# Attention's packed score operands: replicated by the stores, loaded in 4 transfers a pair, projected two slots earlier

## The chip, the cores and the metric

One core of a Trainium2 chip. The metric is the device time of one execution in microseconds (us). TensorE, VectorE, ScalarE, GpSimd and SyncE are PE, DVE, ACT, POOL and SP in the profile; DMAs are issued by SP unless said otherwise.

## The reference

A decoder layer on x of (32, 128, 128) and a context of (32, 120, 128), float32: batch B = 32, D = 128, H = 16 heads of 8, FF = 512, 8 experts, 2 chosen for each token.

```python
x = _layernorm(x + _attn(x, x, x, sa..., True), ln1_g, ln1_b)
x = _layernorm(x + _attn(x, ctx, ctx, ca..., False), ln2_g, ln2_b)
x = _layernorm(x + _moe(x, ...), ln3_g, ln3_b)
```

`_attn` projects queries, keys and values with a bias, takes `softmax(Q K^T / sqrt(8))` for each head, weights the values with it, and applies `wo`. `True` is the causal mask.

## The kernel before, in words

**Three blocks.** The attention block (self and cross attention, and routing of the first 20 tiles of tokens) comes first, then the routing of the rest, then the experts with the last norm. The change touches the first alone.

**Units, slots and sub-slots.** A unit is one batch element of one kind, self (S) or cross (C): 64 units. `ORDER` puts S0 to S13 first (`AHEAD = 14`) and then two crosses, two selfs, and so on; when the selfs are used up, crosses follow each other. All engines walk the same hand-written list of slots: slot n works on unit n, from slot -10 to 69, and each has four sub-slots u = 0 to 3 (four heads each). In sub-slot (n, u) PE computes (`scores`, L570) the natural scores of unit n + 4 (`LEAD`; queries on the rows, L589, with the causal mask added for selfs by one matmul, L580), of which DVE takes the row maxima (`row_maximum`, L873), and the transposed scores of unit n (L596), which ACT turns into probabilities (L765); for selfs POOL then zeroes what is masked (L1020). Each kind of score has two banks of PSUM, so PE runs at most two sub-slots ahead of DVE and ACT.

**The packed operands.** Scores need float32 accuracy from bf16 matmuls, so queries and keys are split into three bf16 parts (0, 1, 2: first, remainder, rest), and the six products of parts that matter are summed by one matmul whose contraction runs over 8 dimensions x 6 slots. `k_pack` and `q_pack` hold them for two heads on 128 partitions: partition 8c + s for dimension c (16 of them, 2 heads) and slot s. Slots 6 and 7 of each eight are filled with ones (keys) and zeros (queries) at the start, 62 rows of a half of 64 take part in the natural scores, and rows 62 and 63 of a half take the negated row maximum in two parts (`shift_rows`, L464) before the transposed scores, which use 64 rows. The two halves of the partitions (`HALF = 64`) hold the even and the odd heads. The tiles are rings of 5 (`RING`), one place for each pair of units.

**How they get there.** A group is four units of one kind. For each, PE turns the source (L512), projects keys (L525) and queries (L536); ACT writes part 0, DVE the remainder, ACT part 1, POOL part 2 (L730 to L748, L908 to L917, L1032 to L1039). SP stores each part to DRAM (L437, L441) and loads it again in the packed layout: `pack(h)` (L445) waits until the ring's place is free (`t_done`) and the parts are stored, and issues 6 loads for the keys (L457) and 6 for the queries (L461), 16 partitions x 8 rows of 512 B (480 B for crosses) each.

```python
KEY_AT = {group: OPENS[group] - 8 for group in GROUPS}
QUERY_AT = {(kind, g): OPENS[kind, g] - 7 if kind == SELF else max(OPENS[kind, g] - 7, CLOSES[SELF, g] + 5) for kind, g in GROUPS}
PACK_AT = {h: max(QUERY_AT[kind, g] + 1, 2 * h - 2 * RING + 2) for h, (kind, g, _) in enumerate(HALF_GROUPS)}
```

`OPENS` and `CLOSES` are the first and the last slot of a group. Pair h is packed by SP in slot `PACK_AT[h]`, and PE needs it at the head of slot 2h - 4. SP's own list of a slot is at L476 to L500: stores of the keys' part 0, of the queries' three parts, the shift rows, the keys' parts 1 and 2, loads of inputs, then the pack.

**The value chain.** For each unit: `weighted_values` (PE, L601), `copy_rows` (ACT, L774), `turn_rows` (PE, L622), `normalised_heads` (DVE, L876), `turn_heads` (PE, L628), `copy_heads` (ACT, L779), `rows_out` (PE, L632), `add_residual` (DVE, L885), `row_stats`, `row_moments`; after each group the norm: `deviation` (POOL, L1041), `normalise` (ACT, L784), `gain` (POOL, L1059), and for selfs `turn_first` (PE, L562) and `copy_first` (ACT, L793), which give the cross queries' source. Two spare PSUM banks m0 and m1 take turns for sources, projections, shift rows and routers; `claim` (L507) waits until the last user has read. The routers' steps are put at fixed slots by the `route` functions (L641, L798, L929, L1074); POOL scatters the routed rows, one tile (two indirect DMAs) a slot in slots 48 to 59, then two tiles a slot in slots 60 to 63.

Of the kernel before, what the change touches and what calls it, by code (L numbers as in the profile page):

```python
# [49 lines left out]
AHEAD = 14  # L50
# [27 lines left out]
FIRST_SLOT, END_SLOT = -10, UNITS + 6  # L78
# [220 lines left out]
def attention(nc, ctx, t, x2_all, banks, tables, rows_dram, counts_first, counts_early, routed, keep_sem):  # L299
# [19 lines left out]
    src_t = [sb(f"src_t{i}", [D, NT]) for i in range(3)]  # L319
# [22 lines left out]
    parts_dram = lambda n: [nc.dram_tensor(f"{n}{i}", (D, PARTS, GB * KEYS[kind]), bf16, kind="Internal").ap() for i, (kind, g) in enumerate(GROUPS)]  # L342
    k_dram = parts_dram("k_dram")
    q_dram = [nc.dram_tensor(f"q_dram{i}", (D, PARTS, NT), bf16, kind="Internal").ap() for i in range(len(GROUPS))]
# [10 lines left out]
    k_ones, q_zeros = sem("k_ones"), sem("q_zeros")  # L355
# [69 lines left out]
    def _(sp):  # L425
# [11 lines left out]
        def store_keys(i, kind, part, ready):  # L437
            sp.wait_ge(ready, i + 1)
            sp.dma_start(k_dram[i][:, part], k_parts[i % 2][:, part, 0:GB * KEYS[kind]]).then_inc(k_stored[i % 2], 16)

        def store_queries(i, part, ready):  # L441
            sp.wait_ge(ready, i + 1)
            sp.dma_start(q_dram[i][:, part], q_parts[i % 2][:, part]).then_inc(q_stored[i % 2], 16)

        def pack(h):  # L445
# [10 lines left out]
            for s in range(SLOTS):  # L456
                sp.dma_start(k_pack[s:128:PITCH, r, :, 0:HB * keys],  # L457
                             k_dram[i].rearrange("(a c) s t -> c a s t", a=NP)[:, :, K_PARTS[s], cols(keys)]).then_inc(packed[r], 16)
            sp.wait_ge(q_stored[i % 2], 16 * PARTS * (i // 2 + 1))
            for s in range(SLOTS):  # L460
                sp.dma_start(q_pack[s:128:PITCH, r],  # L461
                             q_dram[i].rearrange("(a c) s t -> c a s t", a=NP)[:, :, Q_PARTS[s], cols(SQ)]).then_inc(packed[r], 16)
# [40 lines left out]
    def _(pe):  # L503
# [137 lines left out]
        def route(n, u):  # L641
# [921 lines left out]
```

## Time and profile before

| | us |
|---|---|
| median of 3 runs (848.2 to 850.23) | 850.02 |
| the profiled execution | 850.72 |
| its span, first to last instruction | 849.0 |
| mean granted clock of TensorE | 0.831 of 2.4 GHz |
| PE busy, matmuls | 563.0 (66%) |
| DVE busy | 376.5 (44%) |
| ACT busy | 357.1 (42%) |
| POOL busy | 377.7 (44%) |
| SP's DMA queue (q1) | 114232 packets, 69.19 MB |

The profile tells for each engine when it was busy and what ended its idle time ("<-"); in a table of stretches each line is one stretch of the span: from and to, its length, the busy time and the number of instructions of PE, PEld, DVE, ACT and POOL in it, the granted clock (1.00 is 2.4 GHz, 0.50 is 1.2 GHz), the DMA engines' busy share and GB/s. PEld is the loading of weights, which overlaps matmuls. Slot n begins with the first exponential of unit n on ACT; the slot boundaries used below are 55.3 (slot 0), 191.7 (slot 16), 256.5 (24), 321.2 (32), 385.7 (40), 454.5 (48), 552.1 (60), and the last exponential ends at 576.8.

### The profile page before, as it was taken

To read this page: it belongs to the slowest core of one execution; us is meant where nothing else is said; L and a number is where in the kernel's file an instruction comes from. 1 tells how busy PE (TensorE), PEld (TensorE's weight loads), DVE (VectorE), ACT (ScalarE), POOL (GpSimd) and SP (SyncE) were. 2 spreads that over 40 slices of the span, in tenths; PEclk is the share of its full clock that TensorE was granted. 3 is DMA by queue.
4 is the path that set the end of the run, shared out by engine and by line. 5 is a ranking of instruction groups with operands and counts; after the bars stand their busy time and mean duration, and the time that the engine had idled before them with its cause. 6 is when DMAs were issued, how large, how long until landed. Compare 5 with 4: busy or idle time off the path is not lost. (4 is left out here: it accounts for less than half of the span.)

```text
span 849.0 us, 18245 instructions
## 1 busy us (share of the span) xinstructions
PE 563.0 (66%) x6064; PEld 409.7 (48%) x6065; DVE 376.5 (44%) x1088; ACT 357.1 (42%) x805; POOL 377.7 (44%) x522
## 2 busy tenths in 40 slices
PE   2655863766865865876785584762302999999872
PEld 1233541543543643643653453641301899999730
DVE  4434532553553553453565443731610344444345
ACT  2124542663562572573474353642201444444323
POOL 6116452634244254254054454365172355555536
PEclk9978887997897797797798766895555999999987
DMA  5332223122323323323313413010832445545362
GB/s 138 97 102 71 70 75 105 39 93 77 87 71 88 85 71 92 87 67 92 80 49 99 109 52 101 25 41 13 178 97 63 138 141 139 143 140 140 90 214 87
DMA packets 118849, 79.52 MB, mean 94 GB/s; under 512 B 30232, under 2 KB 108312, under 8 KB 118776
## 3 DMA queue, kind: packets, MB, share of 16 engines
q1 hardware_dynamic: 114232, 69.19, 30.3%
q0 software_dynamic: 4544, 9.38, 3.2%
q8 instruction: 43, 0.70, 0.4%
q14 instruction: 30, 0.25, 0.1%
HBM read 52.14 MB, written 25.85 MB: 92 GB/s over the span
## 5 line engine op out<-in xcount | busy, mean ns | idle before, releaser
L873 DVE TENSOR_REDUCE row_max<-bank 128x4 f32<-128x512 f32 (+1 forms) x256 | 170.9, 669 | 260.4 <-PE bank L589 259.7
L765 ACT ACTIVATE probs<-bank 128x512 f32<-128x512 f32 (+1 forms) x256 | 149.8, 597 | 240.8 <-PE bank L596 239.7
L589 PE MATMUL bank<-k_pack,q_pack 62*128 62x120 bf16 (+1 forms) x1024 | 109.1, 240 | 59.9 <-DMA q_pack<-q_dram 59.9
L1020 POOL TENSOR_SCALAR_AFFINE_SELECT probs<-probs 128x512 f32<-128x512 f32 x128 | 80.3, 636 | 140.4 <-ACT probs L765 140.1
L589 PEld LDWEIGHTS bank<-k_pack,q_pack 62*128 62x128 bf16 x1024 | 67.1, 105 | 127.6 <-DMA q_pack<-q_dram 61.4
L1491 POOL DMA_INDIRECT result_dram<-result,where x78 | 74.7, 957 | 83.8 <-DVE result L1436 62.5
L596 PE MATMUL bank<-q_pack,k_pack 64*120 64x128 bf16 (+1 forms) x1024 | 107.4, 246 | 0.0
L1400 ACT ACTIVATE hidden<-bank,b_all 128x256 f32<-128x256 f32 x156 | 64.8, 471 | 77.2 <-PE bank L1354 76.5
L580 PE MATMUL bank<-mask,ident_b 128*128 128x512 bf16 x128 | 55.6, 434 | 52.7 <-DMA q_pack<-q_dram 52.2
L1364 PEld LDWEIGHTS bank<-w_all,hidden 128*128 128x128 f32 x624 | 75.6, 192 | 2.0
L1364 PE MATMUL bank<-w_all,hidden 128*128 x624 | 75.8, 275 | 0.0
L1354 PE MATMUL bank<-x_t,w 128*128 128x256 f32 x312 | 75.4, 385 | 0.0
L596 PEld LDWEIGHTS bank<-q_pack,k_pack 64*120 64x120 bf16 (+1 forms) x1024 | 71.0, 129 | 1.5 <-ACT probs L765 0.6
L1354 PEld LDWEIGHTS bank<-x_t,w 128*128 128x128 f32 x312 | 57.4, 194 | 6.4
L625 PE MATMUL bank<-ident,values 128*128 128x128 f32 x128 | 30.3, 321 | 41.9 <-ACT values L777 41.9
L1028 POOL CAST max_parts<-row_max 128x32 bf16<-128x32 f32 x32 | 6.7, 209 | 102.2 <-DVE row_max L873 102.2
L618 PE MATMUL bank<-probs,v_ext_cross 120*32 120x128 f32 x1024 | 45.2, 332 | 10.3 <-DVE summed_self L893 6.2
L618 PE MATMUL bank<-probs,v_ext_self 128*32 128x128 f32 x1024 | 41.1, 310 | 15.7 <-DVE summed_cross L893 6.4
L580 PEld LDWEIGHTS bank<-mask,ident_b 128*128 128x128 bf16 x128 | 12.9, 101 | 70.1 <-DMA q_pack<-q_dram 39.7
L1344 PE MATMUL bank<-ident,x_rows 128*128 128x128 f32 x78 | 15.5, 282 | 45.1 <-DMA x_rows<-rows_dram 45.1
L618 PEld LDWEIGHTS bank<-probs,v_ext_cross 120*32 120x32 f32 x1024 | 34.7, 132 | 17.1 <-ACT probs L765 13.6
L618 PEld LDWEIGHTS bank<-probs,v_ext_self 128*32 128x32 f32 x1024 | 31.4, 123 | 21.6 <-issue 13.6
(295 smaller groups left out, 967.2 us busy)
## 6 DMA issues: line engine op xcount, KB each, us to landing
q_pack<-q_dram SPq DMA_DIRECT2D x192, 64.0 KB, 2.3
w<-in_L_xattn_e_w SPq DMA_DIRECT2D x39, 256.0 KB, 2.7
q_dram<-q_parts SPq DMA_DIRECT2D x48, 128.0 KB, 1.8
k_pack<-k_dram SPq DMA_DIRECT2D x96, 64.0 KB, 2.3
k_pack<-k_dram SPq DMA_DIRECT2D x96, 60.0 KB, 2.4
x_rows<-rows_dram SPq DMA_DIRECT2D x39, 130.0 KB
f_y<-result_dram SPq DMA_DIRECT2D x16, 256.0 KB, 6.2
k_dram<-k_parts SPq DMA_DIRECT2D x24, 128.0 KB, 1.7
```

What stands on the lines that cost most here:

```text
L580: nc.tensor.matmul(bank[:], ident_b[:], mask[:].rearrange("p h k -> p (h k)"), start=True, stop=False)
L589: mm = nc.tensor.matmul(bank[:, i * keys_n:(i + 1) * keys_n], q_pack[r0:r0 + ROWS, r_n, a, j_n * SQ:(j_n + 1) * SQ], k_pack[r0:r0 + ROWS, ...
L596: mm = nc.tensor.matmul(t_bank[u % 2][0:keys, i * SQ:(i + 1) * SQ], k_pack[r0:r0 + HALF, r, a, j * keys:(j + 1) * keys], q_pack[r0:r0 + HA ...
L618: mm = nc.tensor.matmul(o_bank[k % 2][32 * j:32 * j + 32, SQ * side:SQ * (side + 1)], flat[:, at:at + 32], probs[0:keys, k % 2, PROB_SLOT[ ...
L625: mm = nc.tensor.transpose(o_bank[k % 2][:, 256 + 128 * side:384 + 128 * side], values[:, k % 2, side], ident[:])
L765: nc.scalar.activation(probs[0:keys, n % 2, 4 * u:4 * u + 4].rearrange("p h q -> p (h q)"), t_bank[u % 2][0:keys, :], ACT.Exp, scale=SCORE ...
L873: v.tensor_reduce(row_max[:, h % 2, j, NAT_SIDE[u], 4 * (u // 2):4 * (u // 2) + 4], n_bank[u % 2][:, 0:4 * keys].rearrange("p (h k) -> p h ...
L1020: gp.affine_select(out=p, in_=p, compare_op=ALU.is_ge, fill=0.0, base=0, pattern=[[0, 4], [1, SQ]], channel_multiplier=-1).then_inc(select ...
L1354: nc.tensor.matmul(hb[2 * i + c // 2][:, c % 2 * BLK:(c % 2 + 1) * BLK], w1[i][:, c * 128:(c + 1) * 128], xt[i][:], start=True, stop=True) ...
L1364: mm = nc.tensor.matmul(yb[i][:, a * D:(a + 1) * D], hid[i][:, c, a * 128:(a + 1) * 128], w2[:, bass.ds(e, 1), c, :].rearrange("p a d -> p ...
L1400: nc.scalar.activation(hid[i][:, c, :], hb[2 * i + c // 2][:, c % 2 * BLK:(c % 2 + 1) * BLK], ACT.Gelu, bias=b1[:, bass.ds(e, 1), c]).then ...
L1491: nc.gpsimd.indirect_dma_start(result_dram, bass.IndirectOffsetOnAxis(ap=where[r][:, a:a + 1], axis=0), res[r][:, a, :], None).then_inc(pl ...
```

## The change

The stores write each part as many times as the six slots hold it (part 0 three times, part 1 twice, part 2 once), so that DRAM holds the packed order, dimension by slot; a pack is then two loads for the keys and two for the queries, 48 partitions x 8 rows of 512 B each. Rows 48 and 49 of each half take the shift. The zeros of `q_pack` go; the ones of `k_pack` are written on partitions 32 to 63 and 96 to 127 only, in two memsets for each place of the ring. Key projections move from two slots after the source's turn to one, all three move one to two slots earlier before the group opens, `AHEAD` becomes 16, the first slot is -11, and there are four source tiles. The store of the queries' part 2 moves behind the shift rows and the keys' stores in SP's list. In the value chain PE weights values in sub-slot 2 instead of 1, turns the rows at the head of the next slot, and does `rows_out` one sub-slot later; ACT and DVE follow. The first router moves 3 slots later, and its scatters go two tiles a slot into slots 50 to 55.

```diff
-Q_PARTS = (0, 1, 2, 0, 1, 0)
-K_PARTS = (0, 0, 0, 1, 1, 2)
 SLOTS = 6
-PITCH = 8
+KEY_SLOTS = (slice(0, 3), slice(3, 6, 2), slice(4, 5))
+QUERY_SLOTS = (slice(2, 5), slice(0, 6, 5), slice(1, 2))
 HALF = 64
-ROWS = HALF - 2
+ROWS = SLOTS * HD
...
-AHEAD = 14
+AHEAD = 16
...
-TURN_AT = {group: OPENS[group] - 10 for group in GROUPS}
-KEY_AT = {group: OPENS[group] - 8 for group in GROUPS}
-QUERY_AT = {(kind, g): OPENS[kind, g] - 7 if kind == SELF else max(OPENS[kind, g] - 7, CLOSES[SELF, g] + 5) for kind, g in GROUPS}
+TURN_AT = {group: OPENS[group] - 11 for group in GROUPS}
+KEY_AT = {group: OPENS[group] - 10 for group in GROUPS}
+QUERY_AT = {(kind, g): OPENS[kind, g] - 9 if kind == SELF else max(OPENS[kind, g] - 9, CLOSES[SELF, g] + 5) for kind, g in GROUPS}
...
         def store_keys(i, kind, part, ready):
             sp.wait_ge(ready, i + 1)
-            sp.dma_start(k_dram[i][:, part], k_parts[i % 2][:, part, 0:GB * KEYS[kind]]).then_inc(k_stored[i % 2], 16)
+            dst, keys = k_dram[i][:, KEY_SLOTS[part], :], GB * KEYS[kind]
+            sp.dma_start(dst, k_parts[i % 2][:, part, 0:keys].unsqueeze(1).to_broadcast([D, PARTS - part, keys])).then_inc(k_stored[i % 2], 16)
...
-            for s in range(SLOTS):
-                sp.dma_start(q_pack[s:128:PITCH, r],
-                             q_dram[i].rearrange("(a c) s t -> c a s t", a=NP)[:, :, Q_PARTS[s], cols(SQ)]).then_inc(packed[r], 16)
+            for c in range(2):
+                sp.dma_start(q_pack[HALF * c:HALF * c + ROWS, r],
+                             q_dram[i].rearrange("(a c i) s t -> c (i s) a t", c=2, i=HD)[c, :, :, cols(SQ)]).then_inc(packed[r], 16)
...
             for i, kind, g in groups_at(QUERY_AT, n - 1):
                 store_queries(i, 0, q_first)
                 store_queries(i, 1, q_split)
-                store_queries(i, 2, q_last)
...
                 store_keys(i, kind, 2, k_last)
+            for i, kind, g in groups_at(QUERY_AT, n - 1):
+                store_queries(i, 2, q_last)
...
         def turn_source(i, kind, g):
-            claim(0)
+            claim(1)
...
-                    mm = nc.tensor.matmul(t_bank[u % 2][0:keys, i * SQ:(i + 1) * SQ], k_pack[r0:r0 + HALF, r, a, j * keys:(j + 1) * keys],
-                                          q_pack[r0:r0 + HALF, r, a, j * SQ:(j + 1) * SQ], start=True, stop=True)
+                    mm = nc.tensor.matmul(t_bank[u % 2][0:keys, i * SQ:(i + 1) * SQ], k_pack[r0:r0 + ROWS + SHIFT, r, a, j * keys:(j + 1) * keys],
+                                          q_pack[r0:r0 + ROWS + SHIFT, r, a, j * SQ:(j + 1) * SQ], start=True, stop=True)
...
             for u in range(NU):
                 scores(n, u)
                 if u == 0:
+                    if opened(n - 2):
+                        turn_rows(n - 2)
+                    if opened(n - 3):
+                        rows_out(n - 3)
                     for _, kind, g in closed_at(n - 5):
                         if kind == SELF:
                             turn_first(g)
                 if u == 1:
+                    if 0 <= (h := n // 2 + 1) < UNITS // 2 and n % 2 == 0:
+                        turn_shift(h)
+                if u == 2:
                     if opened(n - 2):
                         turn_heads(n - 2)
                     if opened(n - 1):
                         weighted_values(n - 1)
-                    if 0 <= (h := n // 2 + 1) < UNITS // 2 and n % 2 == 0:
-                        turn_shift(h)
-                if u == 2:
...
                 if u == 3:
-                    if opened(n - 1):
-                        turn_rows(n - 1)
-                    if opened(n - 2):
-                        rows_out(n - 2)
...
     @block.vector
         def ones(r):
-            v.memset(k_pack[:, r].rearrange("p a t -> p (a t)"), 1.0).then_inc(k_ones, 1)
+            for r0 in (32, 96):
+                v.memset(k_pack[r0:r0 + 32, r].rearrange("p a t -> p (a t)"), 1.0).then_inc(k_ones, 1)
...
             for u in range(NU):
+                if scored(n):
+                    row_maximum(n + LEAD, u)
                 if u == 0 and opened(n - 2):
                     normalised_heads(n - 2)
-                if scored(n):
-                    row_maximum(n + LEAD, u)
...
-                    if opened(n - 3):
-                        add_residual(n - 3)
                 if u == 1 and opened(n - 3):
+                    add_residual(n - 3)
...
     @block.gpsimd
-        for r in range(RING):
-            gp.memset(q_pack[:, r].rearrange("p a t -> p (a t)").bitcast(fp32), 0.0).then_inc(q_zeros, 1)
...
-            if 48 <= n < 48 + FIRST_TILES and u == 2:
-                first_router.scatter([n - 48])
+            if 50 <= n < 50 + FIRST_TILES // 2 and u in (1, 3):
+                first_router.scatter([2 * (n - 50) + u // 2])
```

`copy_heads` and `copy_rows` of ACT move from u = 2 to u = 3 of the slot; the key and query store and load functions change alike.

## Rows read from the trace of the kernel before

**Rows 1.** Stretches: start, slots 0-15, 16-39, one period, 40-47, 48-59, and after attention
```profile
0.00:55.30 55.30, 24.44 (x116) 10.82 (x117) 23.15 (x32) 8.52 (x15) 16.52 (x32) 0.95 0.39 111
55.30:191.70 136.40, 91.30 (x1213) 56.11 (x1213) 61.48 (x143) 66.65 (x144) 64.20 (x102) 0.86 0.27 78
191.70:385.70 194.00, 134.59 (x1841) 88.82 (x1840) 93.28 (x229) 99.49 (x220) 77.11 (x123) 0.84 0.30 82
256.50:321.20 64.70, 44.54 (x613) 29.32 (x612) 31.11 (x77) 32.96 (x74) 25.70 (x41) 0.84 0.30 82
385.70:454.50 68.80, 49.12 (x653) 34.96 (x652) 39.03 (x117) 35.87 (x82) 23.78 (x41) 0.82 0.27 72
454.50:552.10 97.60, 66.23 (x897) 49.57 (x892) 48.59 (x135) 47.67 (x110) 50.47 (x70) 0.73 0.28 75
...
576.80:849.00 272.20, 184.38 (x1144) 159.42 (x1142) 103.47 (x402) 86.16 (x208) 129.27 (x136) 0.82 0.45 123
```

**Rows 2.** Costliest groups of the page: the natural scores; last the idle time before them
```profile
L589 PE MATMUL bank<-k_pack,q_pack 62*128 62x120 bf16 (+1 forms) x1024 | 109.1, 240 | 59.9 <-DMA q_pack<-q_dram 59.9
L580 PE MATMUL bank<-mask,ident_b 128*128 128x512 bf16 x128 | 55.6, 434 | 52.7 <-DMA q_pack<-q_dram 52.2
```

**Rows 3.** PE's waits (us, times, longest) in the period, 256.5 to 321.2
```profile
PE bank L589 <- DMA q_pack<-q_dram: 7.5, 1, 7.5
PE bank L580 <- DMA q_pack<-q_dram: 5.1, 1, 5.1
PE bank L625 <- ACT values L777: 3.5, 6, 0.9
PE bank L618 <- DVE summed_cross L893: 1.7, 4, 0.8
PE bank L618 <- DVE summed_self L893: 1.4, 2, 1.1
```

**Rows 4.** PE's waits in slots 0 to 15 (two), 40 to 47, 48 to 59
```profile
PE bank L580 <- DMA q_pack<-q_dram: 14.6, 3, 6.8
PE bank L589 <- DMA q_pack<-q_dram: 12.9, 1, 12.9
...
PE bank L589 <- DMA q_pack<-q_dram: 11.0, 2, 6.0
...
PE bank L589 <- DMA q_pack<-q_dram: 14.5, 2, 8.6
```

**Rows 5.** SP's queue in order of time, around the stall that ends at 275.8
```profile
255.57 8.54 SPq L443 DMA_DIRECT2D q_dram<-q_parts  x3
...
265.62 4.61 SPq L457 DMA_DIRECT2D k_pack<-k_dram  x6
270.26 3.82 SPq L461 DMA_DIRECT2D q_pack<-q_dram  x6
```

**Rows 6.** DMA of the page: issues, KB each, us to landing; SP's queue, packets, MB, share
```profile
q_pack<-q_dram SPq DMA_DIRECT2D x192, 64.0 KB, 2.3
x_all<-in_x SPq DMA_DIRECT2D x8, 256.0 KB, 3.0
q1 hardware_dynamic: 114232, 69.19, 30.3%
```

**Rows 7.** Stretches: 31 us without a stall, and two that follow each other
```profile
222.00:253.00 31.00, 23.36 (x324) 15.05 (x324) 17.66 (x44) 21.78 (x49) 16.69 (x28) 1.00 0.23 68
...
461.30:468.80 7.50, 4.54 (x72) 2.78 (x71) 5.73 (x14) 5.26 (x12) 5.97 (x9) 1.00 0.36 106
468.80:475.70 6.90, 6.12 (x75) 4.71 (x75) 2.80 (x9) 2.83 (x9) 5.75 (x8) 0.53 0.32 102
```

**Rows 8.** The start: PE's second stall, and the ones of k_pack (min/median/max ns)
```profile
54.02 0.61 PE L580 MATMUL bank<-mask,ident_b 128*128 128x512 bf16 x1 [8.43 <-DMA q_pack<-q_dram]
L862 DVE MEMSET k_pack<- x5: 1765/1765/1765, 1.3 to 15.3; 128x2048 bf16 x5
```

**Rows 9.** POOL's scatters in order of time, in slot 60
```profile
558.04 0.97 POOL L295 DMA_INDIRECT rows_dram<-second_rows,second_slot  x1 [0.30 <-issue]
```

More of the change, by code:

```diff
@@ L318, in attention @@
     ctx_in = [sb(f"ctx_in{i}", [SK, GB, D]) for i in range(2)]
-    src_t = [sb(f"src_t{i}", [D, NT]) for i in range(3)]
+    src_t = [sb(f"src_t{i}", [D, NT]) for i in range(4)]
     x1_t = [sb(f"x1_t{i}", [D, NT]) for i in range(2)]
@@ L520, in turn_source @@
                 src = x2_all[:, GB * g + j, :] if kind == SELF else ctx_in[g % 2][:, j, :]
-                mm = nc.tensor.transpose(m0[:, j * keys:(j + 1) * keys], src, ident[0:keys, 0:keys])
+                mm = nc.tensor.transpose(m1[:, j * keys:(j + 1) * keys], src, ident[0:keys, 0:keys])
             mm.then_inc(src_done, 1)
-            free[0] = ((src_copied, i + 1),)
+            free[1] = ((src_copied, i + 1),)
         def project_keys(i, kind, g):
@@ L548, in project_values @@
             for j in range(GB):
-                mm = nc.tensor.matmul(m0[0:keys, j * D:(j + 1) * D], src_t[i % 3][:, j * keys:(j + 1) * keys], wv[kind][:], start=True, stop=True)
+                mm = nc.tensor.matmul(m0[0:keys, j * D:(j + 1) * D], src_t[i % 4][:, j * keys:(j + 1) * keys], wv[kind][:], start=True, stop=True)
             mm.then_inc(v_done, 1)
@@ L726, in copy_source @@
             act.wait_ge(src_done, i + 1)
-            wait(act, v_done, i - 2)
-            nc.scalar.activation(src_t[i % 3][:, cols], m0[:, cols], ACT.Copy).then_inc(src_copied, 1)
+            wait(act, v_done, i - 3)
+            nc.scalar.activation(src_t[i % 4][:, cols], m1[:, cols], ACT.Copy).then_inc(src_copied, 1)
         def keys_first(i, kind):
@@ L799, in route @@
             r1, r2 = first_router, second_router
-            if (n, u) in ((41, 1), (41, 3), (42, 1)):
-                r1.copy_turned(((41, 1), (41, 3), (42, 1)).index((n, u)))
-            if (n, u) == (43, 2):
+            if (n, u) in ((44, 1), (44, 3), (45, 1)):
+                r1.copy_turned(((44, 1), (44, 3), (45, 1)).index((n, u)))
+            if (n, u) == (46, 0):
                 r1.exp_logits()
-            if (n, u) == (45, 0):
+            if (n, u) == (48, 0):
                 r1.exp_gap()
-            if n in (43, 44, 45) and u in (1, 3):
-                r1.copy_rows(n - 43, u // 2)
+            if n in (46, 47, 48) and u in (1, 3):
+                r1.copy_rows(n - 46, u // 2)
             if (n, u) in ((57, 1), (57, 3)):
@@ L840, in _ @@
                 if u == 2:
-                    if opened(n - 2):
-                        copy_heads(n - 2)
-                    if opened(n - 1):
-                        copy_rows(n - 1)
                     for i, kind, g in groups_at(KEY_AT, n - 1):
@@ L849, in _ @@
                 if u == 3:
+                    if opened(n - 2):
+                        copy_heads(n - 2)
+                    if opened(n - 1):
+                        copy_rows(n - 1)
                     for i, kind, g in groups_at(QUERY_AT, n):
@@ L974, in _ @@
                         queries_rest(i, kind)
[L975 to L976 removed]
                 if u == 1 and opened(n - 3):
+                    add_residual(n - 3)
+                if u == 2 and opened(n - 3):
                     row_stats(n - 3)
[L979 removed]
+                if u == 3 and opened(n - 3):
                     row_moments(n - 3)
```

58 lines of the change are left out of this document (28 added, 30 removed).

## The prediction

> **What bounds the kernel now.** I read the stretches first [rows 1], cut at slot boundaries. Attention takes 576.8 us of the span of 849.0, the start of it 55.3; routing and experts take 272.2, and nothing there is touched. In the steady part the order repeats every 8 slots; the period from 256.5 to 321.2 takes 64.7 us, 8.1 a slot. PE's matmuls are busy in 44.5 of them, DVE in 31.1, ACT in 33.0, POOL in 25.7, and the DMA engines are busy at 0.30. So no engine is full; what ends the idle time must tell. The page's costliest groups do [rows 2]: PE's natural scores stood idle 59.9 + 52.2 = 112.1 us because `q_pack` had not landed. These are 16 stalls, one for each group: 8.4 us before slot 0 [rows 8], 27.5 in slots 0 to 15, 11.0 in slots 40 to 47, 14.5 in slots 48 to 59 [rows 4], 12.6 in the period [rows 3] and so some 37.8 in the three periods of slots 16 to 39. That is 99 us; the 13 that remain are the first stall, the start's own chain.
>
> SP's queue shows why [rows 5]. The queries' last store ends at 264.1, then come the shift rows, 6 loads for keys at 265.6 and 6 for queries from 270.3 to 274.1, at 0.64 us each, and the last lands 2.3 us after its issue [rows 6], which is when PE resumes at 275.8. For the first pair of a group the pack is issued in slot OPENS - 6 and wanted at the head of slot OPENS - 4; the loads alone take 8.5 us of that.
>
> **The loads.** Twelve issues become four. The row nearest in size is the load of x, 256 KB in one transfer, which lands in 3.0 us where a load of 64 KB takes 2.3 [rows 6]. A load of 192 KB lies between: 2.3 to 3.0, I take 2.9. Its issue has 384 rows of 512 B instead of 128. Lower bound 0.6 us each, upper bound three times 0.64 = 1.9. I take 0.7: pack and landing then take 4 x 0.7 + 2.9 = 5.7 us, and with the upper bound 7.7 + 2.9 = 10.6.
>
> **Two slots earlier.** With `QUERY_AT` = OPENS - 9, both terms of `PACK_AT` give 2h - 8 for a group's first pair, and the ring gives the same for its second. Each pack is issued in slot 2h - 8 and wanted at 2h - 4. At 5.8 us a slot that is 23 us from the head of its slot. Off go the queries' third part in sub-slot 2 and its store, some 5 us, then 5.7 or 10.6. The stalls go entirely, with 7 us to spare even at the upper bound; each of the two edits would nearly do alone. The last cross group's QUERY_AT is 52 and its pack 53 for slot 56, three slots instead of one. Worth: the 99 us above.
>
> **The stores** write 6 copies instead of 3, three issues as before. In a pair of slots that adds 384 packets of 1 KB to about 1536 + 384; at 0.303 x 849 x 16 / 114232 = 36 ns a packet [rows 6], doubled for the size, 1.7 us on 16 engines. At a DMA share of 0.30 this lies beside other work; if the lead were lost it would cost that 1.7 a pair. The queries' third store is put behind the shift rows and the keys' third part: it waits for ACT's sub-slot 2 and POOL's sub-slot 3, less than a slot, inside the spare. SP queues nothing urgent behind it but the shift rows of the next pair, two slots later.
>
> **The clock.** In the period it is 0.84, so (1 - 0.84) / 0.5 = 0.32 of the time, 20.7 us, ran at 1.2 GHz, mostly behind the stalls; about 4 of these lie inside them. What low clock costs a slot: 75 PE instructions busy 6.12 us at 0.53 against 72 in 4.54 at 1.00 [rows 7], 82 ns against 63, a factor 1.3. So 16.7 us at 1.2 GHz become 12.9: -3.8 a period. In the other stages, with the shares of [rows 1]: 38 us low less 8 in stalls gives -6.9 in slots 0 to 15; 25 less 4 gives -4.8 in 40 to 47; 53 less 5 gives -11.0 in 48 to 59, of which I take half, since the clock falls there after a stretch with no DMA stall at all: PE busy 4.54 of 7.50, then 0.53 [rows 7].
>
> **The longer value chain.** PE waits for ACT's `values` 3.5 and for the residual sum 3.1 us a period [rows 3]. `turn_rows` still follows `copy_rows` by one sub-slot, but projections now sit between in many slots, and DVE's `add_residual` leaves sub-slot 0, where the keys' and queries' remainders are. Between nothing and all 6.6 I take half, -3.3. Added: `turn_shift` loses the weighted values ahead of it; after `turn_first`, on the same bank, it now waits for ACT's exponential and `copy_first`, about 1.3 us, once a group of selfs: +1.2 a period. Matmuls on 48 or 50 rows instead of 62 or 64 stream the same columns: nothing.
>
> **The start.** Five memsets of 1.77 us on DVE [rows 8] become ten, one per 32 partitions; the free size is unchanged, so I take the same duration each, at best half. Six stand before the first keys' remainder, four before the second group's. They eat what the short pack saves, so the first score stays near 28 us (bounds 24 to 33). The stall before slot 0 goes, the stage falls from 55.3 to 45. POOL's five memsets go, off the path.
>
> **POOL's scatters** now take two tiles a slot in 50 to 55: 4 x 1.27 = 5.1 us [rows 9], with the norm's and the split's share some 6.3 a slot. POOL bounds those six slots, 38 us; the other six of that stage take 6.1. In 60 to 63 its 16 scatters (20.3 of 24.7 us) bound before and after: nothing changes. The first router's links move with it and cost the same, as DVE's rows are the same.
>
> **The sum,** against the profiled execution. Start 45. Slots 0 to 15: 136.4 - 27.5 - 6.9 - 7 + 3 = 98. Period: 64.7 - 12.6 - 3.8 - 3.3 + 1.2 = 46.2, three times 138. Slots 40 to 47: 68.8 - 11.0 - 4.8 - 3.3 + 1.2 = 51. Slots 48 to 59: 97.6 - 14.5 - 5.5 - 3 = 74.6, held at 75 by POOL. Then 24.7 and 272.2. In all 703.9, and 1.7 around the span (850.72 - 849.0) make 705.6; the profiled run is 0.7 above the median, so 705 against 850.
>
> **Rivals.** (a) *Only the stalls go.* The value waits keep their distance of one sub-slot, and the clock keeps falling on short waits. For it: it did at 468.8 without a stall [rows 7]; PE still waits on two double-buffered kinds of scores. Against: through 31 us with no stall the clock stayed at 1.00, with PE's matmuls busy in 23.4 of them [rows 7]. Time: 850.7 - 99 = 752. Chance 0.15. The Trainium skill, TensorE: Matmul & The Clock Gate, A second HAM failure mode: psum-queue depth-cycling, says that frequent short idling between groups of matmuls can let the clock swing as long waits do; by that rule this rival would win, and the stretch before 468.8 shows one such fall, that from 222 to 253 none.
>
> (b) *The packs stay late.* SP works its list in order, and the pack stands behind the shift rows, the third parts and both `stored` waits. If replicated stores and loads take 10 us more than I say, about half the stalls remain, 49 us, and with them the clock: 752 + 49 = 801. Against: DMA share 0.30 and 7 us of spare. Chance 0.06.
>
> (c) *Slower than before: a load runs on few DMA engines.* A pack has 4 x 384 packets of 36 ns, 55.3 us of engine time; on 16 engines 3.5, on 3 engines 18.4. A pair of slots takes 16.2 now, so from 3 engines down the loads set the pace: with the stores, 20.7 x 32 = 662 for attention's pairs instead of 522, 990 in all. For it: nothing here has shown a transfer to 48 partitions. Against: 48 divides over 16 as 16 partitions did. Chance 0.04. The Trainium skill, DMA: Bandwidth & Descriptors, section on why a DMA increments its semaphore by 16, says that a transfer runs on the largest number of engines up to 16 that divides the slowest dimension of both sides, which gives 16 for 48; no row shown here can confirm it.
>
> (d) *The lead does not do what it says,* because the ring of 5 holds each pack until slot 2h - 8 ends rather than begins. Then 5.8 us of the spare go, and at the upper bound of the issue it is gone: single stalls of 1 to 3 us, 725. Chance 0.05.
>
> **Numbers.** Forecast 0.70: 705. If all value waits and all low clock return, 3 x 3.3 + 5.5 + 7 + 3 less and an earlier start give 675; the upper end reaches (a), 755. The range leaves out (b), (c) and a little of either tail. About 0.3%, 2.5 us, is what a measurement of this kernel can tell from no change. Faster by more than that: the forecast, (a), (b) and (d), 0.95; within 0.01; slower 0.04.
>
> **What would show it.** Right: no row "PE <- DMA q_pack" over 1 us after the start; a period of 8 slots at 45 to 48 us; granted clock above 0.95 in slots 16 to 39; SP's pack of four issues under 4 us; landing near 2.9. Wrong: issue near 1.9 us a load, landing above 5, a period at 52 with the clock at 0.85 (a), PE's first score after 33 us, or slots 50 to 55 longer than 6.5 us with PE waiting for POOL's `max_parts`.

## The result, and the profile after

The kernel after takes 776.83 us (median of 4 runs, 770.24 to 781.75), the kernel before beside it 849.11: ratio 0.9144 [0.9073, 0.9214], in brackets the 95% interval, here and below. The forecast was 705, its range 675 to 755. Direction right, gain half of what was forecast: 72 us instead of 145. The profiled execution took 775.84 us, its span is 774.1, its mean granted clock 0.824.

Stretches of the kernel after, columns as in [rows 1]: start, slots 0-15, 16-39, one period of 8 slots, 40-47, 48-59, 60-63, and after attention.

```profile
0.00:48.20 48.20, 30.41 (x118) 13.06 (x121) 32.86 (x37) 10.41 (x18) 13.09 (x28) 1.00 0.77 183
48.20:154.20 106.00, 84.12 (x1196) 52.96 (x1210) 61.34 (x143) 64.11 (x141) 67.22 (x108) 0.95 0.57 131
154.20:314.70 160.50, 129.99 (x1817) 86.75 (x1836) 92.50 (x227) 96.16 (x216) 75.32 (x120) 0.88 0.57 128
210.30:261.90 51.60, 41.49 (x611) 27.78 (x612) 30.93 (x77) 32.37 (x75) 25.83 (x42) 0.93 0.59 133
314.70:380.60 65.90, 54.97 (x648) 39.06 (x650) 35.65 (x97) 36.42 (x82) 25.40 (x43) 0.74 0.47 103
380.60:472.10 91.50, 74.26 (x893) 55.34 (x888) 50.05 (x150) 49.61 (x116) 45.09 (x66) 0.63 0.33 80
...
472.10:498.90 26.80, 19.71 (x218) 15.00 (x218) 8.76 (x40) 12.48 (x31) 18.13 (x22) 0.59 0.11 35
...
498.90:774.10 275.20, 185.77 (x1144) 160.87 (x1144) 103.37 (x402) 86.36 (x209) 129.26 (x136) 0.81 0.44 122
```

Attention ends at 498.9 instead of 576.8; the rest is 3.0 longer. The period fell from 64.7 to 51.6, not to 46.2; slots 60 to 63 took 26.8 instead of 24.7. The clock did not return: slots 40 to 47 went from 0.82 down to 0.74, slots 48 to 59 from 0.73 to 0.63, and PE's matmuls there are busy 74.3 us, where before it was 66.2 for the same work. Slots 48 to 59 are 6 us shorter although 14.5 us of stalls left them.

The page's groups of the natural scores, which answer to [rows 2], and its DMA rows, which answer to [rows 6].

```profile
L589 PE MATMUL bank<-k_pack,q_pack 48*128 48x128 bf16 (+1 forms) x1024 | 110.9, 241 | 12.9 <-issue 7.6
L580 PE MATMUL bank<-mask,ident_b 128*128 128x512 bf16 x90 | 37.8, 420 | 4.9 <-DMA q_pack<-q_dram 4.6
...
q1 hardware_dynamic: 122424, 81.56, 44.3%
...
q_pack<-q_dram SPq DMA_DIRECT2D x64, 192.0 KB, 4.8
k_pack<-k_dram SPq DMA_DIRECT2D x32, 192.0 KB, 4.1
```

The 112.1 us of waiting for `q_pack` are 4.6, one wait ahead of the first score. That score comes at 26.70, as this line of PE's timeline shows [rows 8]:

```profile
26.70 0.58 PE L580 MATMUL bank<-mask,ident_b 128*128 128x512 bf16 x1 [4.58 <-DMA q_pack<-q_dram]
```

The ones of `k_pack` are ten memsets now, in DVE's groups of the stretch up to 49:

```profile
L862 DVE MEMSET k_pack<- 32x2048 bf16 x10 | 17.6, 1765 | 5.5 <-issue 3.9 <-PEq L1552 1.2 <-ACT k_parts L733 0.5
```

SP's queue in the steady part, which answers to [rows 5]. A pack is now two lines of two issues.

```profile
189.91 0.96 SPq L456 DMA_DIRECT2D k_pack<-k_dram  x2
190.91 0.99 SPq L460 DMA_DIRECT2D q_pack<-q_dram  x2
```

PE's waits in the period, us, times and longest, which answer to [rows 3]:

```profile
PE bank L625 <- ACT values L776: 3.3, 5, 1.2
PE bank L618 <- DVE summed_self L893: 1.5, 3, 0.7
PE bank L557 <- ACT x_t L795: 1.4, 1, 1.4
...
PE bank L618 <- DVE summed_cross L893: 0.9, 2, 0.7
...
PE bank L557 <- POOL max_parts L1029: 0.9, 1, 0.9
```

The stalls of 12.6 us are gone. Two waits at L557 are new; this is `turn_shift`, and it waits for ACT's `copy_first` (`x_t`) and for POOL's split of the maxima (`max_parts`). In the whole execution they are 10.9 us (8 times) and 8.6 (7 times). In order of time, PE's timeline shows those for `x_t` in slots 16 to 44:

```profile
156.76 0.39 PE L557 MATMUL bank<-ident_b,max_parts 128*32 128x128 bf16 x2 [1.36 <-ACT x_t L795]
186.42 0.28 PE L557 MATMUL bank<-ident_b,max_parts 128*32 128x128 bf16 x2 [1.36 <-ACT x_t L795]
237.82 0.28 PE L557 MATMUL bank<-ident_b,max_parts 128*32 128x128 bf16 x2 [1.36 <-ACT x_t L795]
289.41 0.40 PE L557 MATMUL bank<-ident_b,max_parts 128*32 128x128 bf16 x2 [1.36 <-ACT x_t L795]
344.38 0.40 PE L557 MATMUL bank<-ident_b,max_parts 128*32 128x128 bf16 x2 [1.35 <-ACT x_t L795]
```

Stretches around these, and one (193.70) with no such wait ahead of it, in order of time:

```profile
156.10:166.30 10.20, 9.54 (x75) 6.30 (x77) 2.77 (x8) 4.77 (x10) 2.66 (x3) 0.50 0.66 152
...
185.00:186.80 1.80, 0.44 (x10) 0.27 (x9) 0.86 (x2) 1.27 (x2) 1.72 (x2) 1.00 0.00 0
186.80:190.20 3.40, 3.40 (x57) 2.58 (x53) 1.07 (x3) 0.96 (x3) 0.59 (x1) 0.51 0.03 7
...
193.70:197.10 3.40, 3.04 (x43) 2.22 (x33) 0.86 (x3) 1.56 (x4) 0.45 (x2) 0.50 0.66 105
238.00:241.40 3.40, 3.40 (x54) 2.54 (x54) 0.86 (x2) 0.85 (x2) 0.78 (x1) 0.51 0.03 7
...
289.20:302.90 13.70, 12.27 (x137) 8.84 (x138) 6.21 (x16) 5.78 (x14) 2.13 (x4) 0.50 0.35 58
330.00:343.90 13.90, 10.28 (x135) 6.39 (x126) 7.53 (x18) 8.73 (x20) 10.80 (x19) 1.00 0.68 155
343.90:371.20 27.30, 24.49 (x229) 18.80 (x229) 11.43 (x33) 11.60 (x27) 5.02 (x8) 0.50 0.22 51
```

At all five the clock falls to 1.2 GHz while PE stands in that wait or up to 0.4 us behind it, and stays there for 10.2, 3.4, 3.4, 13.7 and 27.3 us. But these are not the only falls: it also falls at 193.7 and 244.9, for 3.4 us each, where the last wait of PE was one of 0.5 us for the residual sum, and at 425.8, for 23.9 us, behind one of 1.0 us for the same. So the rows tell a coincidence until a run takes `turn_shift`'s waits away; experiments 9 and 10 do.

### The profile page after: what moved, and what is told of

It reads as the page before. It is cut to its first block and busy times, and to the rows that moved or that the text cites. A ratio compares the mean times of both kernels' runs of the same rounds, so it can differ in the third digit from the quotient of the medians.

```text
span 774.1 us, 17958 instructions
## 1 busy us (share of the span) xinstructions
PE 579.2 (75%) x6026; PEld 423.0 (55%) x6065; DVE 384.5 (50%) x1093; ACT 355.6 (46%) x805; POOL 373.5 (48%) x517
## 3 DMA queue, kind: packets, MB, share of 16 engines
q1 hardware_dynamic: 122424, 81.56, 44.3%
## 5 line engine op out<-in xcount | busy, mean ns | idle before, releaser
L764 ACT ACTIVATE probs<-bank 128x512 f32<-128x512 f32 (+1 forms) x256 | 152.3, 601 | 181.0 <-PE bank L596 179.6
L589 PE MATMUL bank<-k_pack,q_pack 48*128 48x128 bf16 (+1 forms) x1024 | 110.9, 241 | 12.9 <-issue 7.6
L596 PE MATMUL bank<-q_pack,k_pack 50*128 50x128 bf16 (+1 forms) x1024 | 111.7, 249 | 0.0
L589 PEld LDWEIGHTS bank<-k_pack,q_pack 48*128 48x128 bf16 x1024 | 66.8, 105 | 76.0 <-issue 60.0
L1399 ACT ACTIVATE hidden<-bank,b_all 128x256 f32<-128x256 f32 x156 | 64.7, 471 | 80.0 <-PE bank L1353 79.3
L596 PEld LDWEIGHTS bank<-q_pack,k_pack 50*128 50x128 bf16 (+1 forms) x1024 | 73.7, 133 | 2.0 <-issue 1.5
L618 PE MATMUL bank<-probs,v_ext_cross 120*32 120x128 f32 x1024 | 49.7, 356 | 10.6 <-DVE summed_cross L893 5.2
L618 PE MATMUL bank<-probs,v_ext_self 128*32 128x128 f32 x1024 | 43.0, 320 | 8.8 <-DVE summed_cross L893 4.5
L618 PEld LDWEIGHTS bank<-probs,v_ext_cross 120*32 120x32 f32 x1024 | 38.0, 142 | 17.2 <-issue 10.0
L580 PE MATMUL bank<-mask,ident_b 128*128 128x512 bf16 x90 | 37.8, 420 | 4.9 <-DMA q_pack<-q_dram 4.6
L1430 DVE TENSOR_TENSOR plain<-bank,b_all 128x256 f32<-128x256 f32 x39 | 16.6, 425 | 48.0 <-PE bank L1363 48.0
```

Of the source, the lines that this page charges most:

```text
L580: nc.tensor.matmul(bank[:], ident_b[:], mask[:].rearrange("p h k -> p (h k)"), start=True, stop=False)
L589: mm = nc.tensor.matmul(bank[:, i * keys_n:(i + 1) * keys_n], q_pack[r0:r0 + ROWS, r_n, a, j_n * SQ:(j_n + 1) * SQ], k_pack[r0:r0 + ROWS, ...
L596: mm = nc.tensor.matmul(t_bank[u % 2][0:keys, i * SQ:(i + 1) * SQ], k_pack[r0:r0 + ROWS + SHIFT, r, a, j * keys:(j + 1) * keys], q_pack[r0 ...
L618: mm = nc.tensor.matmul(o_bank[k % 2][32 * j:32 * j + 32, SQ * side:SQ * (side + 1)], flat[:, at:at + 32], probs[0:keys, k % 2, PROB_SLOT[ ...
L764: nc.scalar.activation(probs[0:keys, n % 2, 4 * u:4 * u + 4].rearrange("p h q -> p (h q)"), t_bank[u % 2][0:keys, :], ACT.Exp, scale=SCORE ...
L1399: nc.scalar.activation(hid[i][:, c, :], hb[2 * i + c // 2][:, c % 2 * BLK:(c % 2 + 1) * BLK], ACT.Gelu, bias=b1[:, bass.ds(e, 1), c]).then ...
```

## The experiments

The time of each is its median; the kernel before ran beside each batch (848.62, 848.56, 851.77, 849.28 and 849.6). A difference of two ratios times 849 is the price in us; the ratios' intervals make it uncertain by 3 to 8 us. "Layout" is the replicating stores with 4 loads, "schedule" the earlier projections, `AHEAD` 16, the moved router and SP's later store of the queries' part 2, "chain" the longer value chain with `turn_shift` in its new place.

**1 to 3. One part at a time.** The kernel before with the layout alone; with the schedule alone (12 loads, 62 and 64 rows); and the kernel after with the old chain.

> The kernel before with the new layout alone: replicating stores, 4 loads a pair, 48 and 50 rows; schedule, order and value chain as before. Theory A (the issue of twelve loads is the larger part of a stall): in the changed kernel a pack is issued in about 2 us and lands 4 to 5 us after its issue, against 7.7 + 2.3 before, so each of the 15 stalls after the first shrinks by 3 to 4 us: 795 to 805. Theory B (the lead is what matters, the bigger and slower transfers eat the saved issue time): the stalls shrink by 1 us or less, 835 to 850.

> The kernel before with the schedule alone: AHEAD 16, projections two slots ahead, four source tiles, the routers' new slots; 12 loads a pair and the old value chain. Theory A (the lead alone hides the loads): no wait of PE for q_pack over 1 us after the start, 775 to 790, about as fast as the full change. Theory B (SP's queue of 12 issues a pair is still late at the faster pace): stalls of 2 to 4 us a group remain, 800 to 820.

> The changed kernel with the value chain of before. My prediction had the longer chain worth 3.3 us a period and some 20 in all: 795 to 800. The rival (each wait keeps its distance of one sub-slot, and turn_shift gets a new wait behind copy_first): the same time as the changed kernel or a little less, 768 to 780.

Measured: layout alone 820.56 (0.9667 [0.9612, 0.9722]), schedule alone 747.08 (0.8795 [0.8737, 0.8854]), layout and schedule 754.09 (0.8879 [0.8827, 0.8931]). None lies in a range that its expectation named: the first is between its two, the other two are faster than both of theirs. PE's waits tell the stalls, two rows of the layout's kernel, then one of the schedule's:

```profile
PE bank L588 <- DMA q_pack<-q_dram: 28.9, 8, 9.0
PE bank L579 <- DMA q_pack<-q_dram: 22.2, 7, 8.6
```

```profile
PE bank L581 <- DMA q_pack<-q_dram: 10.8, 2, 10.5
```

With the layout alone 51 of the 112 us of stalls stay, and of the 61 that go only 28 show in the time. The schedule alone leaves 10.8 us, 10.5 of them ahead of the first score, and is 30 us faster than the whole change. So the lead does the work, and the two other parts together cost time.

**4. The late clock, pushed by more work.** From slot 40 the cross scores are multiplied twice, the transposed ones where no natural scores are left.

```diff
+            if n >= 40:
+                for i in range(4):
+                    if nat and kind_n == CROSS:
+                        nc.tensor.matmul(bank[...], q_pack[...], k_pack[...], start=True, stop=True)
+                    if main and not nat:
+                        nc.tensor.matmul(t_bank[u % 2][...], k_pack[...], q_pack[...], start=True, stop=True)
```

> The changed kernel with each natural score matmul of cross units issued twice from slot 40 on, and each transposed one in slots 60 to 63, into the same bank: 4 more matmuls a sub-slot, about 0.9 us more PE work a slot at 2.4 GHz, the output unchanged. Theory A (the late stage is slow because PE idles in short waits and the clock falls to 1.2 GHz there): the granted clock in slots 40 to 63 rises above 0.9, and this part gets 10 to 25 us shorter in spite of the added work: 755 to 768. Theory B (the clock does not respond, or the waits bound that stage): the added work is added or hidden, 776 to 795.

Measured 777.56 (0.9181 [0.913, 0.9232]). Slots 40 to 47 and 48 to 59, at the same ends as above:

```profile
314.70:380.60 65.90, 55.93 (x783) 40.84 (x783) 37.37 (x100) 38.45 (x87) 26.31 (x44) 0.83 0.51 115
380.60:472.10 91.50, 75.45 (x1039) 57.71 (x1036) 48.25 (x148) 47.26 (x109) 44.55 (x63) 0.72 0.30 72
```

The clock rose from 0.74 to 0.83 and from 0.63 to 0.72, and 281 more matmuls took what it gave. No gain.

**5. Rows of the contraction.** The kernel after, and the one with the old chain, with 62 and 64 rows as before (rows 48 to 61 of `q_pack` zero, POOL's memsets back).

```diff
-                sp.dma_start(q_pack[HALF * c + ROWS:HALF * c + ROWS + SHIFT, r], max_t[...]
+                sp.dma_start(q_pack[HALF * c + HALF - SHIFT:HALF * (c + 1), r], max_t[...]
...
-                                           k_pack[r0:r0 + ROWS, r_n, a, ...],
+                                           k_pack[r0:r0 + HALF - SHIFT, r_n, a, ...],
```

> The changed kernel with matmuls on 62 and 64 rows again: the queries' rows 48 to 61 of each half hold zeros (POOL's five memsets are back), the keys' hold ones, the shift rows lie at 62 and 63; replicated stores and 4 loads stay. Theory R (the granted clock is lower because the score matmuls use 48 and 50 rows of the array instead of 62 and 64): the clock rises from 0.82, PE's busy time in attention falls by 10 us or more, 755 to 768. Theory D (what the new layout costs comes from its DMAs, or the rows do not matter): within run-to-run spread of the changed kernel, 770 to 782.

> The kernel of the experiment with the old value chain (layout and schedule new, 754.1 us), with 62 and 64 rows again. Theory R: as fast as the schedule alone with 12 loads or faster, 738 to 748, and a granted clock of 0.86 or more in place of 0.83. Theory D: 750 to 757.

Measured 761.07 (0.8971 [0.8946, 0.8997]) and 742.39 (0.8748 [0.8721, 0.8776]). The zero rows give 15 us back with the new chain, 11 with the old one, and the granted clock of the whole execution rises with them: four executions without them stand at 0.793 to 0.824 and four with them at 0.831 to 0.837 (new chain), 0.831 to 0.855 and 0.854 to 0.873 (old chain). And 742.39 beside the schedule's 747.08: by the ratios the layout's DMAs are worth 4 us, give or take 5.5, once the lead is there, so a gain from them is not shown by this pair.

**6. Schedule and chain, 12 loads, 62 and 64 rows.**

> The kernel before with the new schedule and the new value chain, 12 loads and 62 and 64 rows as before. Theory V (the longer value chain costs some 20 us by itself, whatever the layout): 765 to 772. Theory W (the longer chain costs only together with the low clock of the 48-row matmuls): 742 to 752.

Measured 765.49 (0.9006 [0.898, 0.9032]), 18 above the schedule alone. The chain costs 18 to 23 us on three bases: 747 to 765, 754 to 777, 742 to 761.

**7. `turn_first` two sub-slots later,** and ScalarE's `copy_first` with it, so that it no longer stands just ahead of `turn_shift` on the bank (slot 44 excepted).

```diff
+                if u == (0 if n == 44 else 2):
                     for _, kind, g in closed_at(n - 5):
```

> The changed kernel with turn_first and copy_first two sub-slots later (except in slot 44), so that turn_shift no longer waits behind them. My term of 1.3 us for each of 8 such waits was measured as 10.9 us in all. Theory A (these waits are on the path): 8 to 11 us less, 765 to 770. Theory B (the time comes back as another wait, behind the moved turn): no change, 773 to 780.

Measured 774.94 (0.9154 [0.911, 0.9197]): nothing. I first read this as "`turn_shift`'s waits are not on the path". The rows of PE's waits in slots 0 to 63 say why that was wrong:

```profile
PE bank L557 <- POOL max_parts L1031: 13.7, 12, 2.0
...
PE bank L566 <- ACT max_t L772: 6.6, 7, 1.0
```

20.3 us against 19.5 in the kernel after: the waits only moved, to POOL and to `turn_first` itself, which now waited for ACT's copy of the shift. So this run says nothing on what the waits cost.

**8. Which engine's order.** On the 742 base, VectorE's part of the chain alone (row maxima first, residual later), and TensorE's and ScalarE's part alone.

> On the base that stood at 742 (layout and schedule new, 62/64 rows, old value chain), VectorE's part of the longer value chain alone: row_maximum goes ahead of normalised_heads in every sub-slot, the residual's addition and the row statistics one sub-slot later; TensorE and ScalarE keep the old order. The full chain on this base costs 18.7 us (761.1). Theory D (VectorE's order is what costs: the value chain waits longer for its turn on VectorE and the score banks' rhythm changes): 755 to 763, with the granted clock near 0.84. Theory P (TensorE's own order costs, as its work of a slot lies in larger lumps between scores): 740 to 747, clock near 0.87.

> The same base, with TensorE's and ScalarE's part of the longer value chain (weighted values in sub-slot 2, rows turned at the head of the next slot, rows_out later, turn_shift alone in sub-slot 1) and VectorE's old order. Theory P: 755 to 763, clock near 0.84. Theory D: 740 to 747. If the cost needs both, both kernels stay under 750; if each costs half, both lie near 751.

Measured 817.71 (0.9613 [0.9566, 0.966]) and 763.12 (0.8962 [0.89, 0.9023]). The second is the whole cost. The first I did not foresee: VectorE's new order without TensorE's makes a wait of its own 49 times, in its row here, since the normalised heads come behind a row maximum that TensorE's old order does not allow for:

```profile
PE bank L631 <- DVE heads L883: 33.9, 49, 1.0
```

That is under half of the 75 us; the value matmuls' waits for the residual sum rose too, from 28.2 to 42.3 us in slots 0 to 63; what makes up the rest is not shown.

**9. Which of TensorE's moves.** On the 742 base `turn_shift` ahead of the value matmuls; the whole change on 62 and 64 rows (761) with `turn_shift` behind them in sub-slot 2; and the same base with `weighted_values` and `copy_rows` back in their old places. The second is

```diff
-                if u == 1:
-                    if 0 <= (h := n // 2 + 1) < UNITS // 2 and n % 2 == 0:
-                        turn_shift(h)
                 if u == 2:
                     if opened(n - 2):
                         turn_heads(n - 2)
                     if opened(n - 1):
                         weighted_values(n - 1)
+                    if 0 <= (h := n // 2 + 1) < UNITS // 2 and n % 2 == 0:
+                        turn_shift(h)
```

> On the 742 base (layout and schedule new, 62/64 rows, old value chain), turn_shift goes ahead of turn_heads and weighted_values in sub-slot 1, as near to POOL's max_parts as in the full change, while the value chain stays short. Theory W (what the longer chain costs is the new waits of turn_shift on max_parts and x_t, 22 us of them in the profile with TensorE's new order): 755 to 763, with those two waits at 15 us or more. Theory L (it is the place of weighted_values, turn_heads and turn_rows among the scores): 740 to 748.

> The full change on 62/64 rows (761 before) with turn_shift behind weighted_values in sub-slot 2, so that its maxima are long done. Theory W: the waits on max_parts and x_t go, and the time falls by 12 us or more, to 742 to 749. Theory L: 758 to 764, whatever becomes of those waits. ScalarE's copy of the shift, in its sub-slot 2, then waits for a later matmul, which may add 1 to 3 us under both.

> The full change on 62/64 rows (761) with weighted_values back in sub-slot 1 and copy_rows back in ScalarE's sub-slot 2; turn_rows, turn_heads and rows_out keep their late places, so TensorE's wait for values has two sub-slots. Theory L1 (weighted_values next to the projections of sub-slot 2 makes the lump): 742 to 750, with the waits for ACT's values under 10 us. Theory L2 (turn_rows and rows_out in sub-slot 0, between ScalarE's and VectorE's work on the first scores of a slot, are what costs): 756 to 764.

Measured 768.23 (0.9082 [0.9006, 0.9159]), 729.12 (0.8553 [0.8495, 0.8611]) and 785.51 (0.9228 [0.9169, 0.9286]). `turn_shift` moved forward alone costs 28 us (0.0334 x 849), moved back alone it gives 35: the direction of theory W on both sides, and more than its ranges (755 to 763, and 742 to 749). The early `turn_shift` brings these two waits in the kernel of 768, 30.2 us in all, and the granted clock of the profiled execution goes from 0.873 to 0.848:

```profile
PE bank L558 <- POOL max_parts L1032: 20.7, 13, 2.7
...
PE bank L558 <- ACT x_t L796: 9.5, 7, 1.4
```

The third run fits neither of its theories. Of the wait for ACT's `values`, 28.9 us in slots 0 to 63 of the 761 kernel, 2.8 are left, and of `turn_shift`'s two waits, 19.5 us, 0.3. Yet it is 22 us slower by the ratios: a larger wait came in their place, 17.6 us before and 70.5 now, since `weighted_values` now reaches its bank before VectorE has summed the residual out of it:

```profile
PE bank L619 <- DVE summed_self L894: 36.7, 29, 2.3
PE bank L619 <- DVE summed_cross L894: 33.8, 25, 2.8
```

**10. The same line on the change as made; the chain's own worth; the scatters.** The kernel after with the late `turn_shift` (48 and 50 rows); the old chain on 62 and 64 rows with `turn_shift` at the head of sub-slot 2; and the two runs on POOL's scatters, one tile a slot in slots 50 to 61, on the 742 and on the 729 version.

```diff
-            if 50 <= n < 50 + FIRST_TILES // 2 and u in (1, 3):
-                first_router.scatter([2 * (n - 50) + u // 2])
+            if 50 <= n < 50 + FIRST_TILES and u == 2:
+                first_router.scatter([n - 50])
```

> The change as it is (48 and 50 rows, long value chain, 777 us), with the one line of turn_shift behind weighted_values in TensorE's sub-slot 2. If turn_shift's place costs the same here as on 62/64 rows (32 us): 741 to 749, granted clock 0.85 to 0.87, no waits on max_parts or x_t at L557. If fewer rows keep the clock down whatever the waits: 755 to 765.

> 62/64 rows, the old value chain (742), turn_shift at the head of TensorE's sub-slot 2. It has only short waits in its old place (2 us on max_parts), so nothing should come of this alone: 738 to 746; the long chain's own gain would then be 742 - 729 = 13 us. If instead the late turn_shift is a gain of its own, 727 to 733, and the long chain gives nothing.

> The same base, with POOL's first scatters one tile a slot in slots 50 to 61 instead of two a slot in 50 to 55. The prediction held that POOL bounds slots 50 to 55 with two tiles each; if that is so, slots 48 to 59 get shorter by 3 us or more, less what three tiles in slots 60 and 61 add there (about 2.5 us each): 739 to 745. If POOL does not bound them, 742 in 48 to 59 unchanged and 60 to 63 longer by up to 5: 743 to 748.

> The 729 version (62/64 rows, long chain, late turn_shift) with the scatters one tile a slot in 50 to 61. On the old chain this moved 2 us at most. If POOL bounds slots 50 to 55 now that PE is faster: slots 48 to 59 from 85.4 to 80 or less, in all 722 to 727. If not: 727 to 732.

Measured 743.01 (0.8752 [0.8719, 0.8785]), 737.13 (0.8695 [0.8661, 0.873]), 740.21 (0.8683 [0.8638, 0.8728]) and 723.99 (0.854 [0.8506, 0.8573]). One line moved takes the change as made from 777 to 743, 33 us. Beside 737.13 the long chain's 729.12 is 8 less by the medians, 12 by the ratios: the chain does gain once `turn_shift` is out of its way. Rows cost 17 us here (0.0199 x 849), as on the other bases. One tile a slot gives 2 and 5 us by the medians; by the ratios 5 [1, 10] on the old chain and 1 [-5, 7] on the new one, which is not clear of nothing. The last version, 724, has the lowest median and beats both kernels.

In the kernel of 743 `turn_shift` no longer waits for `max_parts` or `x_t` at all. The 33 us are more than the 19.5 us of waits that went: over slots 0 to 59 the stages are 28.4 us shorter (423.9 to 395.5), and 19.1 of these are PE's busy time (343.3 to 324.3) for the same matmuls. The other waits did not fall; that for the residual sum rose from 18.4 to 25.1.

Slots 0-15, 16-39, 40-47 and 48-59 of the change as made with the late `turn_shift` (743):

```profile
49.80:150.00 100.20, 83.81 (x1196) 54.15 (x1210) 60.62 (x143) 64.61 (x141) 67.04 (x108) 0.93 0.57 134
150.00:295.70 145.70, 117.58 (x1818) 80.36 (x1836) 91.72 (x227) 96.23 (x217) 75.48 (x120) 0.96 0.64 139
...
295.70:357.10 61.40, 51.00 (x648) 37.32 (x649) 35.43 (x97) 36.46 (x82) 25.33 (x43) 0.78 0.51 110
357.10:445.30 88.20, 71.89 (x893) 55.72 (x888) 49.52 (x150) 49.67 (x117) 45.18 (x66) 0.64 0.36 87
```

The same stages with 62 and 64 rows as well (729):

```profile
47.70:144.90 97.20, 80.22 (x1196) 51.16 (x1210) 60.57 (x143) 64.52 (x140) 66.97 (x108) 0.98 0.61 146
144.90:287.80 142.90, 114.48 (x1817) 77.75 (x1835) 91.86 (x227) 96.13 (x216) 75.46 (x120) 0.99 0.64 141
287.80:341.80 54.00, 42.74 (x649) 30.60 (x650) 35.01 (x97) 36.20 (x82) 25.39 (x43) 0.97 0.60 125
341.80:427.20 85.40, 61.62 (x895) 47.31 (x890) 49.65 (x150) 49.66 (x116) 45.14 (x66) 0.79 0.36 92
```

And slots 48-59 and 60-63 with one tile a slot on top (724):

```profile
339.60:414.10 74.50, 54.51 (x891) 42.03 (x888) 49.18 (x150) 49.57 (x117) 41.53 (x62) 0.89 0.41 100
414.10:445.30 31.20, 18.72 (x218) 14.21 (x218) 8.74 (x40) 12.55 (x31) 21.63 (x25) 0.61 0.12 38
```

At a granted clock of 1.00 the natural scores take the same time with 48 and with 62 rows. Both lines are of the stretch 160 to 190, the first of the 743 kernel, the second of the 729 one:

```profile
L589 PE MATMUL bank<-k_pack,q_pack 48*128 48x128 bf16 (+1 forms) x88 | 8.0, 217 | 1.1 <-issue 0.8
L590 PE MATMUL bank<-k_pack,q_pack 62*128 62x128 bf16 (+1 forms) x82 | 7.5, 217 | 1.0 <-issue 0.5
```

From kernel to kernel the matmul counts of a stage are the same within 4; what falls is their busy time, 130.0 to 117.6 to 114.5 us in slots 16 to 39, and beside it the clock rises from 0.88 to 0.96 to 0.99. The last version takes 10.9 us off slots 48 to 59 and adds 3.8 in 60 to 63, which took 27.4 (427.2 to 454.6).

## Why the prediction missed

**What held.** The stalls went, all but the first. The four issues of a pack take under 2 us (1.95 above, forecast 4 x 0.7), the first score came at 26.7 (24 to 33), the ten memsets on 32 partitions take 1765 ns each as the five on 128 did. `turn_shift` waits 1.36 us for `copy_first` once a group, as priced at 1.3. Rivals (b), (c) and (d) did not come: no late pack, no DMA bound. Queue q1 took 0.443 x 774.1 x 16 / 122424 = 44.8 ns a packet, from 36.

**The step that failed most: `turn_shift`, priced at +1.2 a period.** I counted the length of one wait, once a group. Moving `turn_shift` back by one line is worth 33 us (experiment 10), against the forecast's 3 + 3 x 1.2 + 1.2 = 7.8. Two things were left out. Without the value matmuls ahead of it, it also reaches POOL's `max_parts` too soon, 8.6 us; the forecast named that wait only as a sign of late scatters in slots 50 to 55. And the clock falls with the waits: slots 16 to 39 stood at 0.88, and at 0.96 with the line moved. Of the 14.8 us that this stage gained, 12.4 are PE's busy time (129.99 to 117.58).

**The clock term.** The forecast let the low clock return with the stalls, -3.8 a period, -6.9, -4.8 and -5.5. Rival (a)'s clock, which keeps falling on short waits, held; the result is even 25 above its 752. Its sign was a period of 52 at 0.85: the period is 51.6, but at 0.93, and the clock is lowest from slot 40 on (0.74, 0.63). The Trainium skill, TensorE: Matmul & The Clock Gate, A second HAM failure mode: psum-queue depth-cycling, says that frequent short idling between groups of matmuls can make the clock swing; this case's falls at waits of 1.4 us, and of 0.5 to 1.0 us, agree. What I took as evidence against it, 31 us at 1.00 [rows 7], was a stretch in which the kernel before had neither a stall nor such a wait: in the whole kernel before, `turn_shift` waits for `max_parts` once, 1.5 us, and never 1.4 us for `x_t`. The new order made them, and I priced an order by the waits of the old one.

**"Matmuls on 48 or 50 rows instead of 62 or 64: nothing."** They stream the same columns, but cost 11 to 17 us on three bases. With the late `turn_shift` the stages 40 to 47 stand at 0.78 with 48 and 50 rows and at 0.97 with 62 and 64, and PE is busy 51.0 against 42.7 us for 648 and 649 matmuls. The price is shown, and since a score matmul takes 217 ns with either at a granted clock of 1.00, it is not the matmul that got slower but the clock that stood lower. Why the clock stands lower with fewer rows is open.

**The longer value chain** I took at about -23 us over the stages (-7, 3 x -3.3, -3.3, -3). By itself it gives 8 to 12. In the period the wait for `values` hardly moved (3.3 against 3.5), that for the residual sum went from 3.1 to 2.4. Over the whole execution, with `turn_shift` late in both, the wait for `values` is 39.9 us with the old chain (737) and 32.8 with the long one (729).

**The start and the rest** took 48.2 for 45, and 275.2 for 272.2, and slots 60 to 63 took 26.8 for 24.7; no run was made on these.

**The loads.** The landing was 4.8 us, above my upper bound of 3.0: a transfer to 48 partitions in 512 B rows is not like the 256 KB load of x. "Each of the two edits would nearly do alone" was wrong for the loads: alone they left 51 us of stalls. The lead alone did it, and the spare hid the longer landing.

**POOL's scatters.** The term "held at 75 by POOL" was about right in size and half right in cause. Once the clock stood, slots 48 to 59 took 85.4 us with two tiles a slot and 74.5 with one, but slots 60 and 61 took part of it back, and 5 us by the medians, 1 by the ratios, are left in the total.

**What remains.** The version with the late `turn_shift` and 62 and 64 rows has 97.2 us in slots 0 to 15 (forecast 98), 142.9 in 16 to 39 (138), 54.0 in 40 to 47 (51), 85.4 in 48 to 59 (75). So the forecast was near that kernel, not the one that was built. Between its 705 and that kernel's 729 lie 10 us in slots 48 to 59, 5 in 16 to 39, 3 in 40 to 47, and some 7 in the start, slots 60 to 63 and the rest. The clock above 0.95 that it forecast for slots 16 to 39 came with the late `turn_shift` (0.96, and 0.99 with the rows as well).

Open: why a wait of 1.4 us is followed by 3.4 us of low clock in one place and 27.3 in another (186.8, 343.9), and why `turn_shift` at the head of sub-slot 2 still gives up to 8 us with the old chain, where it had waited only 2 us; the wait for `values` fell there from 46.9 to 39.9.

## What to carry to other kernels

Price a move by who it now stands next to: for every instruction that changes place, list what used to give its inputs time to arrive, and check each of its producers, not only the new neighbour. On an engine whose clock falls with short idling, a new wait can cost more than its length: 19.5 us of them were worth 33 here, though in experiment 9 30.2 us of them cost 28. So after removing long stalls look next for the short ones, and try moving the waiting instruction behind independent work before anything larger. A contraction over fewer rows was not free here, though the matmul's time at full clock did not depend on them; where the zero rows are there already, keep them until a run says otherwise.

## What the runs showed of the hardware

- Score matmuls on 48 and 50 partitions instead of 62 and 64 made the kernel 11, 15 and 17 us slower on three bases, with a lower granted clock (0.93 against 0.98, 0.96 against 0.99, 0.78 against 0.97 and 0.64 against 0.79 by stage). At a granted clock of 1.00 a score matmul took 217 ns with either.
- Five waits of PE of 1.35 to 1.36 us were followed by 10.2, 3.4, 3.4, 13.7 and 27.3 us at 1.2 GHz; falls also came behind waits of 0.5 to 1.0 us.
- Repeating score matmuls raised the granted clock from 0.74 to 0.83 and from 0.63 to 0.72, and gained no time (777.6 against 776.8).
- A load of 192 KB to 48 partitions in rows of 512 B lands in 4.1 to 4.8 us and is issued in 0.5; one of 64 KB to 16 partitions lands in 2.3 and is issued in 0.64 [rows 5, 6].
- A memset of 32 partitions takes as long as one of 128, 1765 ns for 2048 bf16 each.
